# Moving the issue of the second expert weights behind the spreading of the first q rows

## The edit

`load_w2()`, the issue of the eight w2 transfers, moves in SyncE's program from behind `load_w1()` to behind `spread_q(0)`. Nothing else changes; the places of the other engines stay.

```diff
             swap(0)
             load_w1()
-            load_w2()
             sp.wait_ge(s["i_rows"], 6)
             zero(0)
             stage_k(0)
...
             load_x(1)
             load_cx(1)
             spread_q(0)
+            load_w2()
             max_rows(0)
             swap(1)
             load_x(2)
```

## The program it belongs to

```python
def _L0_ffn_ref(hidden_states, router_w, router_b, w1, b1, w2, b2):
    ...
    def body(acc, expert):
        w1e, b1e, w2e, b2e, ce = expert
        hmid = jax.nn.gelu(x @ w1e + b1e, approximate=False)
        return (acc + (hmid @ w2e + b2e) * ce[:, None], None)
    out, _ = jax.lax.scan(body, jnp.zeros_like(x), (w1, b1, w2, b2, c.T))
    return out.reshape(b, s, h)
x = _layernorm(x + _L0_attn_ref(x, ...), axis=-1)
x = _layernorm(x + _L0_xattn_ref(x, ctx_1024, ctx_1024, ...), axis=-1)
x = _layernorm(x + _L0_ffn_ref(x, ...), axis=-1)
```

## Baseline

| | |
|---|---|
| time, median of 3 runs | 612.85 us (611.88 to 615.43) |
| profiled execution: its time / its span | 612.78 us / 610.7 us |
| TensorE matmul busy | 576.6 us, 94% |
| VectorE / ScalarE / GpSimd busy | 73% / 66% / 51% |
| hardware queue of SyncE (q1) | 20.78 MB, 11.6% of 16 engines |

### Its profile

How to read it: one execution, slowest core, us unless ns; L and a number is a source line. 1 busy time by engine, 2 the same in 40 slices (tenths; PEclk the granted TensorE clock), 3 DMA queues, 4 the chain that set the end, 5 groups by cost and what they waited for, 6 DMA issues and landing times. The chain is left out here.

```text
span 610.7 us, 17220 instructions
## 1 busy us (share of the span) xinstructions
PE 576.6 (94%) x6780; PEld 414.3 (68%) x6780; DVE 445.0 (73%) x1504; ACT 405.2 (66%) x520; POOL 314.2 (51%) x199
## 2 busy tenths in 40 slices
PE   7988888999999999999999999999999998899994
PEld 3534645777677767777677867786787766676664
DVE  2646578668887888778888889778878886276456
ACT  3316565886569755885689656975588558866661
POOL 6445334464367446664356445834566445155553
PEclk9997999999999999999999999999999999899998
DMA  5940111010200030002100120003000110000000
GB/s 114 264 128 20 30 55 36 4 30 17 59 21 2 23 96 3 21 3 75 44 20 3 48 72 20 3 13 104 4 22 3 44 47 4 3 19 1 2 18 18
DMA packets 31607, 23.08 MB, mean 38 GB/s; under 512 B 2808, under 2 KB 30216, under 8 KB 31528
## 3 DMA queue, kind: packets, MB, share of 16 engines
q1 hardware_dynamic: 30089, 20.78, 11.6%
q10 hardware_dynamic: 1087, 0.77, 0.5%
q0 software_dynamic: 352, 0.43, 0.4%
HBM read 13.90 MB, written 5.46 MB: 32 GB/s over the span
## 5 line engine op out<-in xcount | busy, mean ns | idle before, releaser
L553 POOL TENSOR_TENSOR gl<-g,gh 128x1024 f16<-128x1024 f32 x96 | 204.2, 2137 | 172.0 <-ACT gh L709 104.3
L720 ACT ACTIVATE g<-ps,b 128x512 f32<-128x512 f32 x256 | 168.5, 687 | 87.6 <-PE ps L1007 86.3
L1376 DVE SCALAR_TENSOR_TENSOR acc<-ps,cw,acc 128x128 f32<-128x128 f32 x448 | 125.8, 343 | 67.6 <-PE ps L1028 50.9
L1026 PE MATMUL ps<-w2h,gh 128*128 128x128 f16 x768 | 133.6, 219 | 1.9 <-DVE acc L1376 1.5
L1028 PE MATMUL ps<-w2h,gl 128*128 128x128 f16 x768 | 133.5, 219 | 0.0
L1027 PE MATMUL ps<-w2l,gh 128*128 128x128 f16 x768 | 133.4, 219 | 0.0
L1005 PE MATMUL ps<-x2h,w1h 128*128 128x512 f16 x256 | 97.9, 382 | 4.7 <-ACT g L720 4.7
L1007 PE MATMUL ps<-x2h,w1l 128*128 128x512 f16 x256 | 97.5, 381 | 0.0
L1006 PE MATMUL ps<-x2l,w1h 128*128 128x512 f16 x256 | 97.4, 380 | 0.0
L1026 PEld LDWEIGHTS ps<-w2h,gh 128*128 128x128 f16 x768 | 75.1, 98 | 18.1 <-issue 10.7
L1027 PEld LDWEIGHTS ps<-w2l,gh 128*128 128x128 f16 x768 | 75.1, 98 | 5.4 <-issue 1.6
(11 more groups left out here) (189 smaller groups left out, 898.9 us busy)
## 6 DMA issues: line engine op xcount, KB each, us to landing
q_rep<-q_parts SPq DMA_DIRECT2D x24, 128.0 KB
x<-in_x SPq DMA_DIRECT2D x8, 256.0 KB, 3.3
q_swap<-q SPq DMA_DIRECT2D x16, 128.0 KB, 2.1
w_stage<-in_L_ffn_w SPq DMA_DIRECT2D x1, 2048.0 KB, 8.6
q_parts<-qx SPq DMA_DIRECT2D x16, 128.0 KB, 2.1
k_rep<-k_parts SPq DMA_DIRECT2D x24, 77.0 KB
out<-fin SPq DMA_DIRECT2D x7, 256.0 KB, 2.5
g<-in_L_ffn_w SPq DMA_DIRECT2D x6, 256.0 KB, 5.6
```

Of the source, the lines that this page charges most:

```text
L553: pool.tensor_tensor(gl[:, j % SPLIT_RING, :, :], g32[:, e % RING, :, :], gh[:, j % SPLIT_RING, :, :], ALU.subtract).then_inc(s["lo"], 1)
L720: act.activation(g32[:, e % RING, h, :], bH[:, h, :], ACT.Gelu, bias=b1[:, e, h:h + 1], scale=1.0 / WS).then_inc(s["gelu"], 1)
L1026: pe.matmul(o, ghb, w2h[:, j, h, :], start=(h == 0), stop=False)
L1376: m = dve.scalar_tensor_tensor(out=(acc_all if e == E - 1 else acc)[:, b, :], in0=second_bank(f, e)[:, b * P:(b + 1) * P], scalar=cw[:, b, ...
```

## A guess before measuring

The start was taken as a chain with no engine full, then TensorE 94% busy; 1.6 us won at x, swallowed by the w2 wait, left about +0.5 us, giving 613.4 us, range 610.8 to 617.5.

## On the chip

Change in run time: +0.44%.

| | before | after |
|---|---|---|
| time, median of 20 runs each | 612.24 us (608.38 to 617.06) | 614.25 us (612.34 to 622.37) |
| ratio to before, 95% interval | | 1.0044 [1.0024, 1.0064] |
| profiled execution: time / span | 612.78 / 610.7 us | 615.89 / 613.9 us |
| TensorE, matmul busy | 576.6 us | 576.2 us |

A forecast was written before the change was run, and what follows sets the result against it.

The forecast's parts named there:

- The wait for x goes, and what follows comes 1.6 us sooner: TensorE's 1.70 us wait at 39.83 for the second group's x goes; fillers, q projection and scores come about 1.6 us sooner.
- The w2 loads are issued from about 42.5 us and move at 278 GB/s: SyncE issues the 2 MB of w2 after the last q spread, near 42.5 us; at 278 GB/s they take about 7.5 us.
- They are complete near 52: The w2 loads, wanted by ScalarE at 49.94, land near 52 us, so kg starts at 54.1 to 54.9 instead of 53.12.
- 0.8 us of slack lie ahead of the means of k: On TensorE, filler matmuls ahead of the means of k leave about 0.8 us of slack against a later kg.
- The sum, +0.5 us: The wait for w2 swallows the 1.6 us won at x; the chain ends about 0.5 us later.
- The lower bound: Lower end of the chain's predicted shift: 0.2 us earlier, the upper end being 0.9 us later.
- A shift of the start passes to the end undiminished: After the start TensorE is 94% busy, so any shift of the start's chain reaches the kernel's end in full.
- a smaller rival: TensorE, idle for those microseconds, is granted the lower clock for longer; no size or chance of its own given.
- The strong rival: Eight w2 issues keep 1.5 us each, kg comes 7 us late, 620 us; slower by over 0.5% had 0.20 overall.

## Looking back

### Why the prediction held its range and missed its sum

The main cause of the measured outcome, 0.44% slower (1.0044 [1.0024, 1.0064]), is that ScalarE, in order, waits 5.39 us for the last of the late w2 loads before it computes kg (the activated k of the second group's linear attention), for which TensorE then stands idle 4.08 us. With ScalarE's first w2 conversion, the step that waits, put behind kg, the changed kernel ran at 0.9991 [0.9963, 1.0019] of the kernel before; with the two loads that it doesn't need issued last, at 0.998 [0.9956, 1.0004]. The first of these had the same mean granted clock as the changed kernel (0.9832 and 0.9830) and a mean time of 611.60 against 614.73 us. The executions are not all of one chip, but the two ratios, each to the kernel before on the same chip, differ by 0.0053 or 3.2 us as well. So the wait ahead of kg costs some 3 us with no part of the clock in it, and that outweighs the 1.9 us that the early x wins. The prediction named this wait and gave 613.4 us in a range of 610.8 to 617.5, with "within 0.5%" the likeliest; 614.25 us was measured. In its point it had some luck: it added 0.5 us to 612.85 us, the median of the three executions known then. The median of 20 is 612.24, and the change cost 2.0 us by the medians and 2.7 us by the ratio, four to five times the 0.5. The point by point account:

- **The wait for x goes, and what follows comes 1.6 us sooner: right.** TensorE's wait of 1.70 us for x is gone; the q projection starts at 42.49 us instead of 44.42 and the scores at 44.84 instead of 46.78, 1.9 us sooner, a little more than the 1.6.
- **The w2 loads are issued from about 42.5 us and move at 278 GB/s: right.** They went out from 42.19, and stretches between 44 and 50 us show 266 to 302 GB/s.
- **They are complete near 52: mis-sized, by 1.5 us.** ScalarE was released at 53.48. The bulk had ended at 51.5, about as estimated, but then a trickle went on for another 1.5 us. Stretches of the kernel after, where the last three numbers are clock, DMA share and GB/s:

```profile
51.00:51.50 0.50, 0.50 (x4) 0.19 (x2) 0.50 (x3) 0.00 (x0) 0.00 (x0) 1.00 0.70 200
51.50:52.00 0.50, 0.50 (x3) 0.10 (x1) 0.50 (x1) 0.00 (x0) 0.00 (x0) 1.00 0.07 22
52.00:52.50 0.50, 0.11 (x1) 0.00 (x0) 0.43 (x3) 0.00 (x0) 0.00 (x0) 1.00 0.07 22
52.50:53.00 0.50, 0.00 (x0) 0.00 (x0) 0.18 (x1) 0.00 (x0) 0.00 (x0) 1.00 0.07 22
```

  A share of 0.07 is about one of 16 engines, and ScalarE was released only after the trickle had ended. Bytes divided by a rate leave such a tail out. So kg started at 55.53, not at 54.1 to 54.9.
- **0.8 us of slack lie ahead of the means of k, TensorE's next step on kg: right.** Kg ended 2.39 us later, the means of k started 1.60 us later.
- **The sum, +0.5 us: this term failed.** The chain at the means of k was 1.60 us late instead of -0.2 to +0.9, from the late end of the transfer, and 2.14 us late at the transposed scores, as the two groups and the fillers before them ran longer at the lower clock (the fillers 6.43 us instead of 6.05). The lower bound was also added up wrongly: kg at 54.1 to 54.9 us instead of 53.12, less 0.8 us of slack, is 0.2 to 1.0 us late, never early.
- **A shift of the start passes to the end undiminished: right in the main.** The first expert matmul was 2.14 us late, the whole kernel 2.7 us by the ratio.
- **The clock had no term in the sum, only a mention as a smaller rival: that was the second miss.** Over the executions 0.01 less of mean granted clock goes with 4.2 us more, and the changed kernel's mean is 0.0035 lower: about 1.5 of the 2.8 us between the means by that fit, which is no experiment. With the idle 4 us filled by 18 more matmuls that compute nothing and ScalarE's wait left in place, the mean clock rose by 0.006 and the time fell from 614.92 to 610.36 us, which is as fast as the kernel before within its interval (1.0008 [0.9974, 1.0041]); that interval overlaps the changed kernel's beside it (1.0049 [1.0021, 1.0078]), so the size is uncertain. In its profiled execution the lower clock was granted all the same, 0.50 from 50 to 52 us, but while ScalarE was still waiting, and the 20 fillers behind took 4.49 us instead of 6.43. It had set in near 49.5 us, before the first of the added matmuls, so by what way they raise the mean clock stays open. The Trainium skill, page "TensorE: Matmul & The Clock Gate", section "HAM oscillation — how this bites in real kernels", has TensorE fall to the lower clock when it waits for a transfer; this case's traces agree in that both profiled executions of the changed kernel, whose TensorE stood idle for some 4 us because ScalarE waited for the loads, were granted 0.50 from 56 to 62 us. But the kernel before fell to 0.50 as well, between 53 and 53.5 us and until 60, without such an idle stretch: TensorE had been busy without a gap since 52.4.
- **The strong rival, eight issues at 1.5 us each and 620 us, didn't come.** The issues took 7.3 us in all; the median was 0.5, the longest 2.9. In the kernel before, behind the 2 MB of w1, none had taken less than 0.8. That w1 in the queue made them slow, the prediction's reason, fits this; no run tested it alone.

What stays open: the version with the conversion behind kg has neither the wait ahead of kg nor the long idle stretch, and yet its mean clock over 12 executions (0.9832, standard error 0.0014) is no higher than the changed kernel's. So the idle stretch isn't all that decides the clock, and how much of the 1.5 us is the change's own isn't settled.

### What to carry to other kernels

When loads are moved later to let something else go first, look for the in-order engine that waits for them and for what stands behind that wait in its program: here one conversion ahead of kg turned a gain of 1.9 us at the scores into a delay of 1.6 us at the means of k. Move the waiting step behind what others need, or issue the loads that nobody waits for last. Where a start is a chain and its engine's clock varies from execution to execution, compare the means of time and of granted clock over many executions; the two profiled executions alone differ by 3.1 us.

### What the runs showed of the hardware that was not expected

- **The tail of a transfer.** After w2's bulk had landed at 51.5 us, the share stayed at 0.07 for 1.5 us at 22 GB/s, about one engine of sixteen; in a second profiled execution of the changed kernel it was 0.13 and then 0.07 until 52.5. With the six loads that ScalarE waits for issued first, it was released at 51.05, and the same share, 0.07 to 0.08, followed from 51.0 to 52.0. Which loads the tail belongs to isn't shown.
- **VectorE held up by GpSimd.** Where k_cos, VectorE's step on kg, now starts inside GpSimd's w2l, the low part of a w2 conversion, it takes 2.20 us instead of 0.69:

```profile
56.18 2.20 DVE L1158 SCALAR_TENSOR_TENSOR k_cos<-kg,cst 128x512 f32<-128x512 f32 x1 [3.50 <-ACT kg L642]
```
```profile
55.70 2.12 POOL L544 TENSOR_TENSOR w2l<-g,w2h 128x1024 f16<-128x1024 f32 x1 [5.36 <-ACT g L612]
```

  W2l ends at 57.82, and k_cos 0.56 us after it. All four profiles in which the two overlap have 2.19 or 2.20 us, the four without overlap 0.68 or 0.69. The Trainium skill, page "SBUF — State Buffer", section "Who interferes with whom", says that a VectorE instruction with two inputs in SBUF contends with a GpSimd instruction that reads SBUF, for ports that are locked exclusively. The traces agree: w2l, which had started first, kept its 2.12 us, and k_cos did not end until it was over. It cost nothing on the chain here: k_cos leads by way of kr to the matmuls at 65.68, which stood behind the transposed scores.
- **The clock of one kernel differs between executions.** Mean granted clocks of the same kernel ran from 0.971 to 0.988 over 19 executions of the changed kernel, and its times from 612.3 to 618.8 us.
- **The lower clock comes behind the scores, with or without an idle stretch.** In the kernel before, TensorE was busy for 2.3 of the 4 us of scores from 48 to 52 us, then without a gap, and the granted clock still fell to 0.50 between 53 and 53.5. In the kernel with the 18 added matmuls it fell during the scores, ahead of them (0.84 from 49.0 to 49.5, then 0.50). With the conversion behind kg it stayed at 1.00 from 42 to 64 us in the profiled execution, though TensorE's program is that of the kernel before.
